# Convolution taps of every tile split over four engines

**Profile.** The page is one execution under the profiler, slowest core; times in us unless marked ns, Lnnn a source line. Parts: engine busy times, 40 slices in busy tenths (PEclk is TensorE's granted clock), DMA queues, the critical chain, the costliest instruction groups (busy, mean ns, idle before and its releaser), DMA issues. The chain is left out here.

```text
span 33021.7 us, 229491 instructions
## 1 busy us (share of the span) xinstructions
PE 22920.8 (69%) x71890; PEld 11176.0 (34%) x71890; DVE 27834.6 (84%) x24360; ACT 12917.5 (39%) x15223; POOL 20094.9 (61%) x10533
## 2 busy tenths in 40 slices
PE   5676767567776776777677667776776766666666
PEld 3333333233333333333333333333333334443443
DVE  8999999888998999899889989998999865664665
ACT  2323333344444444444444444444444433332333
POOL 4444444577777777777777777777777753332332
PEclk8887878899999999999999999999999977776777
DMA  1000000244444444444444444444444431111111
GB/s 34 10 9 10 9 10 9 90 143 148 144 139 152 140 143 142 149 141 144 143 148 143 140 153 140 143 140 150 141 143 145 146 90 33 33 35 31 33 35 32
DMA packets 1138516, 3271.19 MB, mean 99 GB/s; under 512 B 165588, under 2 KB 179764, under 8 KB 1100624
## 3 DMA queue, kind: packets, MB, share of 16 engines
q1 hardware_dynamic: 1137488, 3259.16, 33.0%
HBM read 2918.13 MB, written 321.13 MB: 98 GB/s over the span
## 5 line engine op out<-in xcount | busy, mean ns | idle before, releaser
L56 POOL TENSOR_TENSOR b_hC<-b_hh,b_Cb 128x784 f32<-128x784 f32 x6144 | 12360.7, 2016 | 5151.3 <-DVE b_hh L1135 4991.4
L1135 DVE TENSOR_TENSOR_SCAN b_hh<-b_dA,PS 128x784 f32<-128x784 f32 x6144 | 10979.0, 1787 | 869.2 <-ACT b_dA L1111 54.4
L52 PE MATMUL PS<-b_hC,ident 128*128 128x512 f32 (+1 forms) x24576 | 9813.7, 524 | 634.3 <-POOL b_hC L56 616.7
L1111 ACT ACTIVATE b_dA<-b_dt,b_Ab 128x784 f32<-128x784 f32 x6144 | 5782.9, 946 | 8819.6 <-DVE b_hh L1135 7910.4
L56 DVE TENSOR_TENSOR PS<-b_dtx,PS 128x784 f32<-128x784 f32 x6144 | 5905.9, 961 | 836.7 <-PE PS L52 544.6
L52 PEld LDWEIGHTS PS<-b_hC,ident 128*128 128x128 f32 x24576 | 4456.1, 201 | 4872.0 <-issue 3379.4
L52 PE MATMUL PS<-b_stk,b_one 96*128 96x512 bf16 (+1 forms) x8192 | 2218.7, 356 | 3892.8 <-DVE b_hh L1135 3624.9
L66 DVE SCALAR_TENSOR_TENSOR PS<-a_pad,a_ker,PS 128x784 f32<-128x784 f32 x2944 | 3061.7, 1040 | 103.1
L56 POOL TENSOR_TENSOR a_side_acc<-a_side_acc,a_side_tmp 128x784 f32<-128x784 f32 x1024 | 2176.2, 2125 | 1038.1 <-ACT a_side_tmp L441 909.3
L52 PE MATMUL PS<-a_pad,a_dg 128*128 128x392 f32 x8192 | 2757.6, 496 | 14.8 <-ACT a_o L448 12.4
L52 PEld LDWEIGHTS PS<-b_stk,b_one 96*128 96x128 bf16 x8192 | 537.6, 101 | 5848.2 <-DVE b_hh L1135 5312.1
(11 more groups left out here) (221 smaller groups left out, 29648.6 us busy)
## 6 DMA issues: line engine op xcount, KB each, us to landing
b_Cb<-c_scratch SPq DMA_DIRECT2D x4096, 392.0 KB, 3.5
b_Cb<-c_scratch SPq DMA_DIRECT2D x4096, 196.0 KB, 3.4
x<-out SPq DMA_DIRECT2D x128, 588.0 KB, 5.1
xs_scratch<-b_tA SPq DMA_DIRECT2D x64, 1176.0 KB, 5.7
b_xv<-xs_scratch SPq DMA_DIRECT2D x64, 1176.0 KB, 9.7
y_scratch<-b_yb SPq DMA_DIRECT2D x192, 392.0 KB, 4.3
b_tA<-y_scratch SPq DMA_DIRECT2D x64, 1176.0 KB, 16.9
sz_scratch<-b_tC SPq DMA_DIRECT2D x32, 1176.0 KB, 8.1
```

The source lines that it names most:

```text
L52: return e.matmul(out, lhsT, rhs, start=start, stop=stop, skip_group_check=True)
L56: return e.tensor_tensor(out=out, in0=a, in1=b, op=op)
L1111: e.activation(dA[g % 3][:, :], dtb[g // 16 % 2][:, :], ACT.Exp, scale=Ab[:, o, c_:c_ + 1]).then_inc(S["s_dA"], 1)
L1135: e.tensor_tensor_scan(out=h, data0=a, data1=x, initial=0.0, op0=ALU.mult, op1=ALU.add).then_inc(S["s_scan"], 1)
```

**Timings so far.**

| | us |
|---|---|
| median of 3 runs | 33004.72 |
| lowest, highest | 32978.16, 33314.05 |
| the profiled execution's own time | 33023.64 |
| its span in the profile | 33021.7 |
| VectorE busy | 27834.6 (84%) |
| TensorE busy | 22920.8 (69%) |
| Pool busy | 20094.9 (61%) |
| ScalarE busy | 12917.5 (39%) |

**Computes.**

```python
# L0, per sample b; rw[b, :] are softmaxed router weights over the 4 experts
h   = silu(bn1(exp_w @ x[b]))                      # 96 -> 576 channels, 28 x 28
ker = sum_e rw[b, e] * dw_w[e]                     # 576 x 25 taps, per sample
h   = silu(bn2(depthwise_conv5x5(h, ker, pad=2)))  # the 25 taps
g   = sigmoid(se_w2 @ silu(se_w1 @ mean(h) + se_b1) + se_b2)
y   = bn3((sum_e rw[b, e] * pw_w[e]) @ (g * h))    # 576 -> 96
out = x[b] + y
# L1 (selective scan) and L2, L3 (Fourier mixing and feed-forward) follow, not touched
```

**Patch.** Every tile now takes 6 or 7 taps on TensorE (6 on even tiles, 7 on odd ones), seven on ScalarE with six adds on Pool, and the last 12 or 11 on VectorE, which adds onto what TensorE has left in the tile's PSUM banks. ScalarE makes the diagonals, one activation of the unit matrix each, in place of Pool. There are three rotating pairs of banks for the taps, and banks 6 and 7 serve the expansion, gates and projection. The next pair is taken up before the join: during a turn its kernels are mixed (`kern`, copied to `ker` in the next turn), its tiles are expanded as those of the present pair come free, and its first two tiles have their TensorE part (tiles numbered 9 and 10) and its first three their side products (9 to 11) done. The diff, cut to its core:

```diff
-TPE = 16
-SIDE = TAPS - TPE
+        SIDE = 7
-            pad = sb("pad", [128, 9, 32, 32]); ker = sb("ker", [128, 9, TAPS]); dg = sb("dg", [128, 2, TPE, 128])
-            acc = sb("acc", [128, L])[:, :]; side_acc = sb("side_acc", [128, 2, L]); side_tmp = sb("side_tmp", [128, 4, L])
+            pad = sb("pad", [128, 9, 32, 32]); ker = sb("ker", [128, 9, TAPS]); kern = sb("kern", [128, 9, TAPS])
+            dg = sb("dg", [128, 3, SIDE, 128])
+            side_acc = sb("side_acc", [128, 3, L]); side_tmp = sb("side_tmp", [128, 4, L])
...
+        def share(T):
+            p = 6 + T % 9 % 2
+            return p, p + SIDE
+        def taps_done(t_):
+            return sum(TAPS - share(q)[1] for q in range(t_ + 1))
+        def window(T, k):
+            return pad[:, T % 9, k // 5:k // 5 + HW, k % 5:k % 5 + HW]
+        def kernel_of(T):
+            return (ker if T < 9 else kern)[:, T % 9, :]
+        def tiles_from(first, past, c, n):
+            return [T for T in range(first, 9 + past) if (c if T < 9 else n) is not None]
...
         def conv_dve(e, c, t, n):
+            convs = tiles_from(2, 2, c, n)
+            def taps(t_):
+                acc = bank(2 * (t_ % 3)).rearrange("p u (h w) -> p u h w", w=HW)
+                k0, before = share(t_)[1], taps_done(t_ - 1)
+                if nth(convs, t_):
+                    e.wait_ge(S["a_conv"], nth(convs, t_))
+                for k in range(k0, TAPS):
+                    e.wait_ge(S["a_tap"], before + k - k0)
+                    stt(e, acc, rows2(window(t_, k)), ker[:, t_, k:k + 1], acc, ALU.mult, ALU.add).then_inc(S["a_tap"], 1)
...
             if c is not None:
-                mix_experts(e, rc, c, ker, dw, "a_ker")
+                e.tensor_copy(ker[:, :, :], kern[:, :, :]).then_inc(S["a_kc"], 1)
+                e.wait_ge(S["a_kc"], 1)
             if t is not None:
                 mix_experts(e, rct, t, wp, pw, "a_wp")
...
+            for t_ in range(9):
                 if c is not None:
+                    taps(t_)
+                if t_ == 0 and t is not None:
+                    gated()
+                if t_ == 1 and n is not None:
+                    mix_experts(e, rc, n, kern, dw, "a_ker")
+                if t_ in (3, 4) and t is not None:
+                    sums(t_ - 3)
             fence(e, "dve")
 
         def conv_act(e, c, t, n):
+            convs, sides = tiles_from(2, 2, c, n), tiles_from(3, 3, c, n)
...
+            def diag(T):
+                kernels_ready(T)
+                if nth(convs, T - 3):
+                    e.wait_ge(S["a_conv"], nth(convs, T - 3))
+                for k in range(share(T)[0]):
+                    ins = e.activation(dg[:, T % 3, k, :], ident[:, :], ACT.Identity, scale=kernel_of(T)[:, k:k + 1])
+                ins.then_inc(S["a_diag"], 1)
...
+            def silu_out(t_):
+                j = col[t_]
+                e.wait_ge(S["a_tap"], taps_done(t_))
+                if t is not None:
+                    e.wait_ge(S["a_proj"], 1 if t_ < 4 else 2)
+                e.activation(halves(o2[:, t_, :]), bank(2 * (t_ % 3)), ACT.Silu, bias=bia[:, 1, j:j + 1], scale=inv[:, 1, j:j + 1],
+                             accum_out=ssum[:, t_:t_ + 1]).then_inc(S["a_out"], 1)
...
+            if c is not None:
+                diag(2)
+            for t_ in range(9):
+                if c is None and n is not None:
+                    expanded(t_)
+                for T in (t_ + 3,):
+                    if T in convs and T < 11:
+                        diag(T)
+                    if T in sides:
+                        side(T)
+                if t is not None and t_ in (1, 2):
+                    project_out(t_ - 1)
+                if c is not None:
+                    silu_out(t_)
+                    if n is not None:
+                        for q in {3: (0, 1, 2), 4: (3,), 5: (4,), 6: (5,), 7: (6,), 8: (7, 8)}.get(t_, ()):
+                            expanded(q)
+            fence(e, "act")
+
+        def conv_pool(e, c, t, n):
+            sides = tiles_from(3, 3, c, n)
+            for i, T in enumerate(sides):
+                sa = side_acc[:, T % 3, :]
+                for q in range(1, SIDE):
+                    m = (SIDE - 1) * i + q - 1
+                    e.wait_ge(S["a_side"], SIDE * i + q + 1)
+                    if q > 1:
+                        e.wait_ge(S["a_sideacc"], m)
+                    tt(e, sa, sa, side_tmp[:, m % 4, :], ALU.add).then_inc(S["a_sideacc"], 1)
...
         def conv_pe(e, c, t, n):
...
+            def conv(T):
+                b, p = 2 * (T % 3), share(T)[0]
+                e.wait_ge(S["a_diag"], nth(convs, T))
+                if T >= 5 and c is not None:
+                    e.wait_ge(S["a_out"], T - 2)
+                elif T >= 3 and c is not None:
+                    e.wait_ge(S["a_out"], T - 2)
+                if T >= 9:
+                    e.wait_ge(S["a_exp"], T - 8)
+                for u in range(2):
+                    for k in range(p):
+                        mm(e, PS[:, b + u, 0:HALF].rearrange("p (h w) -> p h w", w=HW), dg[:, T % 3, k, :],
+                           window(T, k)[:, 14 * u:14 * u + 14, :], k == 0, False)
+                if nth(sides, T):
+                    e.wait_ge(S["a_sideacc"], (SIDE - 1) * nth(sides, T))
+                for u in range(2):
+                    ins = mm(e, PS[:, b + u, 0:HALF], ident[:, :], side_acc[:, T % 3, u * HALF:(u + 1) * HALF], False, True)
+                ins.then_inc(S["a_conv"], 1)
...
+            for t_ in range(9):
+                if t_ + 2 in convs:
+                    conv(t_ + 2)
+                if t is not None and t_ < 2:
+                    project(t_)
+                if c is not None and n is not None:
+                    for q in {2: (0,), 3: (1, 2), 4: (3,), 5: (4,), 6: (5,), 7: (6,), 8: (7, 8)}.get(t_, ()):
+                        expand(q)
             fence(e, "pe")
```

More of the change, by code:

```diff
@@ L330, in conv_init_pe, with nth @@
             fence(e, "pe")
-        used_a = signals("a_x2 a_res a_st a_tailm a_fc1 a_z a_fc2 a_gate a_ker a_wp a_exp_mm a_exp a_diag a_side a_sideacc a_conv a_tap "
-                         "a_out_pe a_out_dve a_proj a_proj_out a_sum")
+        used_a = signals("a_x2 a_res a_st a_tailm a_fc1 a_z a_fc2 a_gate a_kc a_ker a_wp a_exp_mm a_exp a_diag a_side a_sideacc a_conv a_tap "
+                         "a_out a_proj a_proj_out a_sum")
         col = [0, 1, 2, 3, 0, 1, 2, 3, 4]
-        on_pe, on_dve = [1, 3, 5, 7], [0, 2, 4, 6, 8]
-        dve_acc = [0, None, 0, 6, 0]
         mixes = [(slice(0, 4), slice(0, 4), 0), (slice(4, 8), slice(0, 4), 4), (slice(8, 9), slice(4, 5), 8)]
-        def window(t_, k):
-            return pad[:, t_, k // 5:k // 5 + HW, k % 5:k % 5 + HW]
+        def share(T):
[9 more added lines that the diff above has]
+            return [T for T in range(first, 9 + past) if (c if T < 9 else n) is not None]
+        def nth(tiles, T):
+            return tiles.index(T) + 1 if T in tiles else 0
         def conv_sp(e, c, t, n):
+            if n is not None:
+                e.dma_start(two(x2[:, :]), xin[:, bass.ds(n * 2, 2), :]).then_inc(S["a_x2"], 16)
             if t is not None:
                 e.dma_start(two(xn[:, :]), xin[:, bass.ds(t * 2, 2), :]).then_inc(S["a_res"], 16)
[L346 to L350, removed]
                 for s in range(2):
@@ L373, in conv_dve, with sums, gated @@
         def conv_dve(e, c, t, n):
+            convs = tiles_from(2, 2, c, n)
[7 more added lines that the diff above has]
+                    stt(e, acc, rows2(window(t_, k)), ker[:, t_, k:k + 1], acc, ALU.mult, ALU.add).then_inc(S["a_tap"], 1)
+            def sums(s):
+                yo = lnt[:, s * L:(s + 1) * L]
+                e.wait_ge(S["a_proj_out"], s + 1)
+                e.wait_ge(S["a_res"], 16)
+                tt(e, yo, yo, xn[:, s * L:(s + 1) * L], ALU.add).then_inc(S["a_sum"], 1)
+            def gated():
+                e.wait_ge(S["a_wp"], 14)
+                e.wait_ge(S["a_gate"], 5)
+                tt(e, wp[:, :, :], wp[:, :, :], sc[:, :].unsqueeze(2).broadcast_to([128, 9, C]), ALU.mult).then_inc(S["a_wp"], 1)
             if t is not None:
@@ L377, in conv_dve @@
             if c is not None:
-                mix_experts(e, rc, c, ker, dw, "a_ker")
+                e.tensor_copy(ker[:, :, :], kern[:, :, :]).then_inc(S["a_kc"], 1)
+                e.wait_ge(S["a_kc"], 1)
             if t is not None:
                 mix_experts(e, rct, t, wp, pw, "a_wp")
-                e.wait_ge(S["a_wp"], 14)
-                e.wait_ge(S["a_gate"], 5)
-                tt(e, wp[:, :, :], wp[:, :, :], sc[:, :].unsqueeze(2).broadcast_to([128, 9, C]), ALU.mult).then_inc(S["a_wp"], 1)
@@ L384, in conv_dve @@
-            sb_acc = acc.rearrange("p (u h w) -> p u h w", u=2, w=HW)
-            for m in range(5):
-                if c is not None:
[L387 to L409, removed]
@@ new lines, in kernels_ready @@
```

(121 more changed lines are left out.)

**After the run.** Faster: a run takes 4.1% less time than it did.

| | before | after |
|---|---|---|
| median, us | 33007.46 (4 runs, 32978.16 to 33314.05) | 31722.42 (4 runs, 31706.94 to 31738.08) |
| span of the profiled execution, us | 33021.7 | 31722.7 |
| first to last gate activation (31 pairs), us | 5712.9 | 4423.0 |
| a pair, mean of these 31, us | 184.3 | 142.7 |
| start of the last pair's gates, us | 6012.7 | 4744.3 |

The medians stand as 0.9611 to 1; over all runs the changed kernel takes 0.9593 of the old time, with a 95% interval of 0.9545 to 0.9641. The profiled spans differ by 1299.0 us; 1268.4 us of it is there when the last pair's gates start, so the convolution holds nearly all of it.

The account below looks back on a forecast made before the run. VectorE was taken to bound the convolution: about 139 us plus 1 to 2 us of waits, so 140 us a pair against 184.3. 33005 - 1418 + 50 gave about 31640 us, range 31400 to 31960.

Parts of the forecast that it names:

- the taps into PSUM cost 1.073 us each: VectorE in the convolution: 23 taps into PSUM took 24.69 us before, and the same price per tap was assumed after.
- VectorE needs 139 us: Convolution, VectorE's time a pair: taps, other work, running beside Pool and the end of a pair, about 139 us.
- 111.6 us of taps: VectorE's taps a pair, cut from 125 to 104, all into PSUM at 1.073 us.
- 17 us of other work: VectorE's mixing of the kernels, gates, sums and the join: 17 us a pair, taken as unchanged.
- 5 us more: VectorE's kernel mixing and sums now run beside Pool: an estimated 5 us a pair.
- 5 us for the end of a turn: End of a pair: the last SiLU and two expansions of about 1 us each, about 5 us.
- the other engines stay below VectorE: Pool, ScalarE and TensorE come close to VectorE's 139 us but stay below, with 1 to 2 us of waits.
- TensorE was put at 117 us: TensorE in the convolution: 348 matmul records a pair at 0.336 us, 117 us, plus waits at a pair's start.
- 115 us forecast: Pool: 54 adds a pair in place of 32, 2.125 us each, at most 115 us, behind about 10 us of start.
- 105 us forecast: ScalarE a pair: side products 60 us, small diagonals 17 us, SiLUs, gates and table loads about 28 us.
- filling the pipeline gives back 50 us: Before the first pair: filling the pipeline costs about 50 us of the 1418 us saved over 32 pairs.
- TensorE's clock might stay at half: Rival: gaps hold TensorE's clock at 0.50, 224 us a pair, kernel near 34300 us; chance of slower 0.03.

**Why the prediction held, and where its steps were off.**

**The main cause: VectorE sets the pace before, and the change takes 56 us a pair from it.** VectorE's part of a pair falls from 182.3 us (184.3 less 2.0 of waiting at the join) to 126. The largest piece is the end of the tile accumulated in SBUF: its 24 taps took 2.51 us each beside Pool, and taps that read the accumulator from PSUM take 1.073 us. That takes the tile from 62.1 us to 26.3. Five tiles at 26.3 us would be 131.6 us, and the 104 taps left are 111.6: the fewer taps are worth 20 us. By single runs: the old kernel with only that tile moved to PSUM took 163.8 us a pair against 184.3; the new kernel with two taps a tile given back to VectorE (122 in place of 104) took 156.7; the new kernel took 142.7. So of 41.6 us, 20.5 come with the accumulator's place alone and 14.0 with the last 18 taps taken from VectorE. The 7.1 between are the new order, the rest of VectorE's SBUF operands and three taps fewer, which no run separates.

**15 of the 56 us came back as a wait at the join.** VectorE ends its taps 126 us into a turn and waits 17.4 us (2.0 before) for TensorE and Pool, which end at nearly the same time. With Pool's adds done on half the columns a pair took 6.7 us less, with 36 of TensorE's matmuls left out 6.2 less, with both 12.6 less. The turn that takes up no next pair has no such work at its end, and takes 125.4 us with a wait of 1.5.

**That the taps into PSUM cost 1.073 us each, whatever Pool does: right.** The changed kernel has 104 of them in a turn, 1040 ns busy each, as before.

**That VectorE needs 139 us: the sum near, its terms off, and in part luck.** The forecast was 111.6 us of taps, 17 us of other work (2 us of the join in it), 5 us more because some of this now runs beside Pool, and 5 us for the end of a turn. The taps took that. The other work took 14.3 us where it had been 14.9, and the 5 us did not come: mixing the next kernels falls into a gap of Pool's (2.21 us for nine instructions; they took 8.46 when giving back taps moved them onto Pool's adds), and the first step of mixing the projection's weights, which had run beside the making of the diagonals on Pool, fell from 4.22 us to 0.93. The end of a turn is 17.4 us, not the 8 to 9 that the forecast comes to with its waits. VectorE's work was thus put 5.6 us too high and the end 9 us too low; that the two nearly cancel is luck, and it is why 140 us a pair was forecast and 142.7 measured (143.3 for a full turn).

**That the other engines stay below VectorE, with 1 to 2 us of waits between them: the step that failed.** TensorE was put at 117 us plus waits. It was busy for 126 us of 143.3. The 22 small records of the gates, 2.9 us, were not in the sum, and the granted clock averages 0.75 in the first 40 us of a turn, after the waits at the join and for the gates, and 1.00 from there on (2.4 GHz), so 28 records of taps cost 11.21 us early and 9.51 later, and 20 of the projection 10.19 and 7.25. With 9 us of gaps in these 40 us and 4 at the join, TensorE's chain alone keeps a pair at 136.0 us, as the run with Pool's adds halved showed. Pool's adds were over-priced (115 us forecast, 101.1 measured, as VectorE reads less beside it), but Pool idles 35.8 us for ScalarE, not 10: before the side products of tile 4 ScalarE stands 16.2 us in front of the first SiLU, which waits for the projection, and later it waits for the expansions. Moving the side products of tile 4 ahead of that SiLU closed the gap and brought only 2.1 us, as TensorE then ends the turn. ScalarE itself stayed below: 105 us forecast, 95.8 busy.

**That filling the pipeline gives back 50 us: too much.** The gates of the first pair start 21.5 us later than before (321.3 against 299.8), and the last turn with taps is 18 us shorter than the others. Against that, a pair saved 41.6 us and not 44.3. The forecast saving of 1368 us (32 x 44.3, less 50) stands against 1268.4 in the two traces. The total missed by only 82 us (31640 forecast, 31722 measured), helped by the scan, which the change does not touch: it took 20655 us in the trace of the changed kernel and 20692 before.

**That TensorE's clock might stay at half: did not come.** At the clock 0.50 of an idle stretch a pair would have taken 224 us. The granted clock is 1.00 for the 85 us in which TensorE works nearly without a gap, and lower only in the first 40 us of a turn.

**What to carry to other kernels.**

Before sharing out work, look for instructions of VectorE that read two operands from SBUF while Pool adds: here they took 2 to 4 times as long (a tap 2.51 us against 1.04, mixing the kernels of a pair 8.46 against 2.21), and reading one operand of the taps from PSUM cured that. When the engine that sets the pace is relieved by a third, add up the next two engines with their waits at the loop's start and at the clock they get there, not by their busy time: they took back a quarter of what was won. And where two chains end together, cutting one can show only a part of what both hide (here half); cut both in one run before judging either.

**What the runs showed of the hardware.**

- VectorE beside Pool: the same tap on 128 x 784 float32 ran in 1033 ns at the shortest and 2498 ns in the median with tile and accumulator in SBUF, and 4270 ns at the longest; with the accumulator in PSUM its mean was 1040 ns. Where the result goes did not matter: reading two operands from SBUF and writing PSUM took 2.51 us beside Pool and 1.04 us else. Pool pays too: 2.125 us an add before, 1.935 with only the slow tile's accumulator moved to PSUM, 1.877 after the change. The Trainium skill, "SBUF — State Buffer", section "Who interferes with whom", states that a VectorE instruction with two SBUF inputs contends with a GpSimd instruction that reads SBUF, and one with at most one does not unless it is in a two-port mode; the trace agrees (2.51 against 1.04 us for a tap).
- The same section of the Trainium skill says that `tensor_scalar` can enter a two-port mode, in which it contends too. The trace agrees: a first tap, a `tensor_scalar` with one SBUF input, took 2.20 us beside Pool's adds and 0.62 us where Pool was idle, and one of 128 x 384 for the projection's weights 2.06 us beside Pool's making of diagonals and 0.42 us without it.
- Taking load from one engine slowed another: with two taps a tile moved from TensorE to VectorE, VectorE came 3.5 us later to the mixing of the kernels, met Pool's adds there, and lost 6.3 us a pair.
